# Attention of a fused token-mixing, delta-rule and mixture-of-experts kernel: ScalarE empties the first unit's turned banks, value products stand behind the third unit's scores, and the second half of the results is summed ahead of scaling

## The chip, the cores and the metric

The kernel runs on one core of one Trainium2 chip. The metric is device time in microseconds (us) of that core, as the median of several runs. Five instruction streams run side by side: PE (TensorE), ACT (ScalarE), DVE (VectorE), POOL (GpSimd) and SP (which here only issues DMAs). Each runs its own instructions in the order written and waits on semaphores for the others.

## What is computed

The program handles 16 sequences of 544 tokens (512 mixed image tokens and 32 text tokens) with 256 channels, all in fp32. A mixing einsum is followed by a delta-rule block with causal filters, and then by the block that the change touches: attention with 16 heads and a mixture of experts. Cut to what matters:

```python
def _attention(x, Wq, Wkva, Wkvb, Wo):
    q = (x @ Wq).reshape(b, t, H, D).transpose(0, 2, 1, 3)         # H = 16, D = 64
    ckv = x @ Wkva                                                 # 32 latent + 32 rope columns
    ...
    q = concatenate([q_nope, _rope(q_rope)]); k = concatenate([kv, _rope(k_rope)]); v = [kv, 0]
    att = where(causal, einsum('bhqd,bhkd->bhqk', q, k) / sqrt(D), -inf)
    y = einsum('bhqk,bhkd->bhqd', softmax(att), v)
    return y @ Wo
x = x + _attention(_rmsnorm(x, w_ln1), Wq, Wkva, Wkvb, Wo)
return x + _moe(_rmsnorm(x, w_ln2), ...)                           # 8 experts, top 2, and one shared
```

## The kernel before

The kernel has three stages, one after the other. The first two (token mixing with the delta rule, then the long filters) end some 2660 us into the span and are not touched. The third stage, `attention(i)` and `rest(i, front)` on each engine, runs over the 16 sequences i. The instruction order of each engine is written out by hand, and semaphores tie the engines together. `front` is true for all sequences but the last: between the experts of sequence i stands the front work of sequence j = i + 1 (gate, mix, norm), which ends in `x1`, the input of j's attention.

The end of `rest`: PE runs 18 expert steps (lines L1292 and L1355; 9 for each half of the tokens) into banks 6 and 7. It spreads the two norm factors of sequence j over the partitions (`spread`, L1033). DVE scales with the first (`scaled(j, 0)`, L1939), then with the second into `x1` (`scaled(j, 1)`, L1941), and then adds the second half of the expert sums to `h` (`result_half(1)`, L2168). PE turns `h` (`result_turn`, L1327) and ACT copies the turned tiles out (`result_copy`, L1689).

`attention(i)`, the head: PE computes the latent keys (L1143) into banks 0 and 1 and ACT copies them to `ck` (L1622). PE computes the values `vt` (L1148, 20 matmuls of 32 columns) into bank 2, and ACT copies those (L1624, L1625). PE then swaps the pairs of `ck` for the rotation (L1153), and for each of the eight query blocks m it runs the projection (L1164) and the swap (L1175). ACT empties each projection (L1631) and DVE rotates it (L2073, L2076, L2077).

Then come 26 score units, numbered from 0. For each, PE computes `scores` (L1127) into banks 0 and 1 or 2 and 3, DVE masks and takes the negated maximum (`top`, L2054 and L2061), ACT takes the exponential and its sum (`soften`, L1616). The weights are turned by PE into three banks in rotation (`turn`, L1210, and L1196 for the reciprocal sums). DVE (`turned_copy`, L2087) or ACT (L1646, L1643) copies each turned bank to `prT`, and PE multiplies by the values (`times_v`, L1221). 50 such slots exist, and the list `ON_ACT` says which engine empties a slot. Slots 0 and 1 belong to unit 0, slots 2 and 3 to unit 1. Scores of units 1 and 2 are issued together behind the turns of unit 0, and scores of unit 3 wait for the exponentials of unit 1. `qlast` (L2081) gathers the last tile of all query blocks for the last four units, and its signal also releases POOL's statistics of the next sequence (L2284 on), which end in a power (L2323) that PE's `stats_turn` (L1045) needs.

## Time and profile before

| | us |
|---|---|
| median of 3 runs | 6242.94 |
| lowest, highest | 6242.37, 6245.31 |
| the profiled execution, its own time | 6240.29 |
| span of its profile | 6238.2 |

The profile shows one execution. Its span is the time from the first to the last instruction, and a row's first number in a timeline is the start in that span. Engines can be busy at the same time. PEclk is the granted clock of TensorE as a share of 2.4 GHz, so 0.50 is 1.2 GHz. The third stage takes the last 3570 us of the span, and one sequence of it about 218.4 us.

### The profile page before, as it was taken

How to read it: one execution, taken by the hardware profiler on the slowest of the kernel's cores; microseconds unless marked ns; L12 is line 12 of the kernel's file. 1: busy time of each engine (PE TensorE's matmuls, PEld its weight loads, DVE VectorE, ACT ScalarE, POOL GpSimd, SP SyncE). 2: the span in 40 equal slices, each digit the busy share in tenths (PEclk: the TensorE clock that was granted, in tenths of full speed). 3: DMA queues.
4: the chain of work that ended last, by engine and by line, in shares of the span. 5: the costliest groups of instructions: out<-in, count | busy, mean ns of one | idle time of the engine just before them, and what ended most of it. 6: DMA issues, size and time to landing. Idle time of an engine off the chain costs nothing.

```text
span 6238.2 us, 95058 instructions
## 1 busy us (share of the span) xinstructions
PE 5428.3 (87%) x37976; PEld 4216.5 (68%) x37976; DVE 3498.9 (56%) x6361; ACT 2422.7 (39%) x6323; POOL 1326.8 (21%) x1031
## 2 busy tenths in 40 slices
PE   3999999999999974459899889989988998998898
PEld 2777777777777763346667667666766766676676
DVE  4444555444455530256675666667566666756664
ACT  2555555555555530123432432343243234324323
POOL 0000000000000000033442442343244234324423
PEclk7999999899999976679999999999999999999999
DMA  3111111111111037400000000000000000000000
GB/s 111 59 47 43 61 43 43 43 61 49 43 61 43 29 84 201 109 22 26 12 22 29 17 14 29 26 12 22 29 16 15 29 26 12 22 29 15 16 29 5
DMA packets 225638, 250.45 MB, mean 40 GB/s; under 512 B 77840, under 2 KB 195856, under 8 KB 222512
## 3 DMA queue, kind: packets, MB, share of 16 engines
q1 hardware_dynamic: 225200, 244.37, 12.5%
q8 instruction: 304, 4.98, 0.3%
q14 instruction: 134, 1.10, 0.1%
HBM read 162.15 MB, written 98.96 MB: 42 GB/s over the span
## 4 chain that ended last, share of the span: by engine, by line
PE 73%; DVE 14%; ACT 7%; SPq 3%; issue 2%; POOL 1%; DMA 1%; POOLq 0%; DVEq 0%; ACTq 0%
PE PS L1292 7%; PE PS L932 4%; PE PS L1355 4%; PE PS L1127 4%; PE PS L917 4%; PE PS L1210 4%; PE PS L840 3%; DVE arena L2061 3%; PE PS L1221 3%; PE PS L965 3%; PE PS L860 3%; PE PS L1164 2%; PE PS L1057 2%; ACT arena L1616 2%; PE PS L1009 2%
## 5 line engine op out<-in xcount | busy, mean ns | idle before, releaser
L1616 ACT ACTIVATE arena<-PS,arena 128x256 f32<-128x256 f32 (+4 forms) x1088 | 573.3, 543 | 390.8 <-DVE arena L2061 384.9
L2319 POOL TENSOR_SCALAR arena<-arena 128x100 f32<-128x100 f32 x17 | 8.2, 485 | 2654.9 <-DVE arena L2234 2652.4
L1889 DVE TENSOR_TENSOR arena<-arena,PS 128x512 f32<-128x512 f32 (+1 forms) x320 | 193.8, 606 | 530.7 <-PE PS L932 529.5
L1127 PE MATMUL PS<-arena 64*128 64x256 f32 (+3 forms) x2048 | 391.3, 491 | 100.3 <-ACT arena L1616 77.3
L1210 PEld LDWEIGHTS PS<-cst,arena 128*128 128x128 f32 (+1 forms) x2880 | 324.6, 145 | 191.7 <-issue 116.1
L1210 PE MATMUL PS<-cst,arena 128*128 128x128 f32 (+1 forms) x2880 | 400.5, 289 | 60.1 <-ACT arena L1616 31.7
L2061 DVE TENSOR_REDUCE arena<-PS 128x2 f32<-128x1024 f32 (+4 forms) x416 | 443.3, 1066 | 14.3
L1695 ACT ACTIVATE arena<-PS 128x272 f32<-128x272 f32 x288 | 114.5, 397 | 723.8 <-PE PS L1292 723.8
L2087 DVE COPY arena<-PS 128x512 f32<-128x512 f32 (+1 forms) x544 | 347.5, 682 | 37.2 <-PE PS L1210 35.5
L1355 PE MATMUL PS<-arena,w_wd 128*128 128x272 f32 x1152 | 332.2, 415 | 0.5 <-DVE arena L2179 0.5
L1292 PE MATMUL PS<-arena,w_wg 128*128 128x272 f32 x1152 | 324.2, 405 | 0.0
L932 PE MATMUL PS<-arena 128*128 128x128 f32 (+1 forms) x2560 | 309.8, 265 | 12.2 <-ACT arena L1494 12.2
L917 PE MATMUL PS<-arena 128*128 128x128 f32 (+1 forms) x2560 | 306.6, 264 | 8.9 <-ACT arena L1490 8.9
L1292 PE MATMUL PS<-arena,w_wu 128*128 128x272 f32 x1152 | 312.8, 394 | 0.0
L932 PEld LDWEIGHTS PS<-arena 128*128 128x128 f32 (+1 forms) x2560 | 276.4, 179 | 42.3 <-ACT arena L1494 24.9
L917 PEld LDWEIGHTS PS<-arena 128*128 128x128 f32 (+1 forms) x2560 | 278.0, 178 | 34.6 <-issue 26.5
L2303 POOL TENSOR_TENSOR arena<-arena 128x640 f32<-128x640 f32 (+9 forms) x400 | 294.1, 735 | 31.3
L1127 PEld LDWEIGHTS PS<-arena 64*128 64x128 f32 x2048 | 165.8, 201 | 183.1 <-ACT arena L1616 106.0
L2323 POOL TENSOR_TENSOR arena<-arena 128x100 f32<-128x100 f32 x17 | 278.0, 16353 | 2.8 <-POOL arena L2320 0.4
L1292 PEld LDWEIGHTS PS<-arena,w_wg 128*128 128x128 f32 x1152 | 227.4, 199 | 56.1 <-issue 7.0
L2054 DVE TENSOR_TENSOR PS<-PS,cst 128x256 f32<-128x256 f32 (+2 forms) x352 | 192.9, 548 | 128.7 <-PE PS L1127 128.1
L1164 PE MATMUL PS<-arena,w_wq 128*128 128x272 f32 x1024 | 259.6, 399 | 2.8 <-ACT arena L1631 2.8
(269 smaller groups left out, 11728.9 us busy)
## 6 DMA issues: line engine op xcount, KB each, us to landing
arena<-FT SPq DMA_DIRECT2D x17, 2560.0 KB, 9.2
arena<-x SPq DMA_DIRECT2D x16, 2048.0 KB, 7.7
FT<-arena SPq DMA_DIRECT2D x48, 512.0 KB, 3.0
TZD<-WRD SPq DMA_DIRECT2D x128, 128.0 KB, 4.9
arena<-TZD SPq DMA_DIRECT2D x16, 1024.0 KB, 4.8
FT<-arena SPq DMA_DIRECT2D x64, 256.0 KB, 3.5
arena<-VD SPq DMA_DIRECT2D x32, 320.0 KB, 5.2
arena<-hnD SPq DMA_DIRECT2D x17, 544.0 KB, 3.6
```

What stands on the lines that cost most here:

```text
L917: last = mm(PS[0:n, 4, P * hh:P * hh + n], XT[0:n, hh, 0:n], X[0:n, hh, 0:n], start=True, stop=True)
L932: last = mm(PS[0:n, 6, P * hh:P * hh + n], X[0:n, hh, 0:n], R[0:n, hh, 0:n], start=True, stop=True)
L1127: last = mm(PS[:, 2 * (n % 2) + e, w * r:w * r + w], qT[rows, m, tok(t)], kz[rows, 0:w], start=True, stop=True)
L1164: last = mm(PS[:, query_bank(m) + a, 0:HALF], wq[:, b, P * QORDER[m]:P * QORDER[m] + P], x1[:, b, cols(a)], start=b == 0, stop=b == KB - 1)
L1210: last = tr(PS[0:NT[k] if t == 4 else P, bank, P * s:P * s + P], src, ident)
L1292: last = mm(PS[:, bank, 0:HALF], w[:, e, b, :], xn[:, b, cols(a)], start=b == 0, stop=b == KB - 1)
L1355: last = mm(PS[:, 6 + m, 0:HALF], wd[:, e, P * m:P * m + P], gu[:, (n - 1) % 2, :], start=e == MOE[0], stop=e == MOE[-1])
L1616: last = A(dst, src, ACT.Exp, bias=nmax[:, t % 2, at:at + 1], accum_out=rsum[:, t % 2, at:at + 1])
L2061: RED(dst, row, AX.X, ALU.max, negate=True).then_inc(max_done.sem, 1)
L2087: CP(prT[0:n_k, q % 6, :], PS[0:n_k, TURN[q % 3], :]).then_inc(pT_v.sem, 1)
L2303: TT(q3[:, :, 0:w], q3[:, :, 0:w], q3[:, :, w:2 * w], ALU.add).then_inc(st_level.sem, 1)
L2323: TT(st4[:, :, 1, :], ms.rearrange("p (g h) -> p g h", h=GH), powers[:, 0:1].to_broadcast([P, 100]).rearrange("p (g h) -> p g h", h=GH), A ...
```

## The change

Five things move.

1. Slots 0 and 1 are emptied by ACT (`n == 0` in `ON_ACT`), ahead of unit 1's exponentials. DVE no longer copies there, and ACT waits for the last rotated query block first, because `prT` shares its place with `qraw`.
2. The values (`values()`) are computed behind the scores of unit 2, into bank 6. ACT copies them behind unit 1's exponentials, and the first `times_v` waits for them.
3. The wait for the copied results of the sequence before (`rT_done`) moves to the second query projection.
4. The `qlast` gather moves on DVE from ahead of unit 1's mask to behind unit 2's maximum.
5. `result_half(1)` stands between `scaled(j, 0)` and `scaled(j, 1)`.

```diff
-ON_ACT = [k is None or q % 4 == 3 for q, (t, b, k, n) in enumerate(SLOTS)]
+ON_ACT = [k is None or n == 0 or q % 4 == 3 for q, (t, b, k, n) in enumerate(SLOTS)]
...
                 last.then_inc(ck_ps.sem, 1)
-                pe.wait_ge(*rT_done(i, 0))
-                for t in range(T):
-                    for b in range(KB):
-                        last = mm(PS[0:NT[t], 2, NOPE * t:NOPE * t + NOPE], x1[:, b, tok(t)], wkva[:, b, 0:NOPE],
-                                  start=b == 0, stop=b == KB - 1)
-                last.then_inc(vt_ps.sem, 1)
...
                         elif m == 1:
-                            pe.wait_ge(*vt_done(i, 1))
+                            pe.wait_ge(*rT_done(i, 0))
...
+                def values():
+                    for t in range(T):
+                        for b in range(KB):
+                            last = mm(PS[0:NT[t], 6, NOPE * t:NOPE * t + NOPE], x1[:, b, tok(t)], wkva[:, b, 0:NOPE],
+                                      start=b == 0, stop=b == KB - 1)
+                    last.then_inc(vt_ps.sem, 1)
...
                     pe.wait_ge(*copied(q))
+                    if q == 0:
+                        pe.wait_ge(*vt_done(i, 1))
...
                         scores(i, 2)
+                        values()
...
-                act.wait_ge(*vt_ps(i, 1))
-                A(vt[:, 0:4, :], PS[:, 2, 0:4 * NOPE].rearrange("p (t c) -> p t c", t=4), ACT.Copy)
-                A(vt[0:LT, 4, :], PS[0:LT, 2, 4 * NOPE:5 * NOPE], ACT.Copy).then_inc(vt_done.sem, 1)
...
                 for n in range(NU + 1):
-                    if n + 1 < NU:
+                    if 0 < n < NU - 1:
                         soften(i, n + 1)
+                    if n == 0:
+                        act.wait_ge(*qT_done(i, QB))
                     for q in range(NSLOT):
                         if SLOTS[q][3] == n and ON_ACT[q]:
                             turned_copy(q)
+                    if n == 0:
+                        soften(i, 1)
+                        act.wait_ge(*vt_ps(i, 1))
+                        A(vt[:, 0:4, :], PS[:, 6, 0:4 * NOPE].rearrange("p (t c) -> p t c", t=4), ACT.Copy)
+                        A(vt[0:LT, 4, :], PS[0:LT, 6, 4 * NOPE:5 * NOPE], ACT.Copy).then_inc(vt_done.sem, 1)
...
-                dve.wait_ge(*qT_done(i, QB))
-                CP(qlast.rearrange("p (m l) -> p m l", m=QB), qT[:, :, tok(T - 1)]).then_inc(qT_done.sem, 1)
...
                     if n == 0:
                         top(i, 1)
                         top(i, 2)
+                        dve.wait_ge(*qT_done(i, QB))
+                        CP(qlast.rearrange("p (m l) -> p m l", m=QB), qT[:, :, tok(T - 1)]).then_inc(qT_done.sem, 1)
...
                 if front:
                     scaled(j, 0, hc, hn)
+                result_half(1)
+                if front:
                     scaled(j, 1, hc, x1, Wt["ln1"])
-                result_half(1)
```

The order on DVE between two sequences, before. L1939 and L1941 are the two scalings, L2168 the second result sum, and L2066 the first instruction of the rotation of `ck`:

```order
L1939 TENSOR_TENSOR arena<-arena,PS 128x512 [waits norm_bc]
...
L1941 SCALAR_TENSOR_TENSOR arena<-arena,w_ln,PS 128x512 [waits norm_bc]
L1941 SCALAR_TENSOR_TENSOR arena<-arena,w_ln,PS 128x32
L2168 TENSOR_TENSOR arena<-arena,PS 128x2x272 [waits dn_ps]
L2066 TENSOR_TENSOR arena<-arena,cst 128x544 [waits cks_ps]
```

The same place in the changed kernel, where L1947 and L1949 are the scalings, L2176 the sum and L2074 the rotation:

```order
L1947 TENSOR_TENSOR arena<-arena,PS 128x512 [waits norm_bc]
L1947 TENSOR_TENSOR arena<-arena,PS 128x32
L2176 TENSOR_TENSOR arena<-arena,PS 128x2x272 [waits dn_ps]
L1949 SCALAR_TENSOR_TENSOR arena<-arena,w_ln,PS 128x512 [waits norm_bc]
L2074 TENSOR_TENSOR arena<-arena,cst 128x544 [waits cks_ps]
```

The sum has moved ahead of the second wait for `norm_bc`.

The order on PE at the head of a sequence's attention, before (L1327 is the last of the result turns, L1143 the keys, L1148 the values, L1153 the swap of `ck`, L1164 the query projections):

```order
L1327 MATMUL PS<-cst,arena 32x128 [waits rT_done]
L1143 MATMUL PS<-arena,w_wkva 128x272 [waits norm_out]
L1143 MATMUL PS<-arena,w_wkva 128x272 x3
L1148 MATMUL PS<-w_wkva,arena 128x32 [waits rT_done]
L1148 MATMUL PS<-w_wkva,arena 128x32 x7
L1148 MATMUL PS<-w_wkva,arena 32x32 x2
L1153 MATMUL PS<-arena,cst 128x272 [waits ck_done]
L1153 MATMUL PS<-arena,cst 128x272
L1164 MATMUL PS<-arena,w_wq 128x272 x4
L1164 MATMUL PS<-arena,w_wq 128x272 [waits vt_done]
```

And in the changed kernel (L1147 is the swap, L1158 the projections):

```order
L1331 MATMUL PS<-cst,arena 32x128 [waits rT_done]
L1143 MATMUL PS<-arena,w_wkva 128x272 [waits norm_out]
L1143 MATMUL PS<-arena,w_wkva 128x272 x3
L1147 MATMUL PS<-arena,cst 128x272 [waits ck_done]
L1147 MATMUL PS<-arena,cst 128x272
L1158 MATMUL PS<-arena,w_wq 128x272 x4
L1158 MATMUL PS<-arena,w_wq 128x272 [waits rT_done]
```

The ten value matmuls are gone from between the keys and the swap.

The order on ACT at the first units, before (L1631 empties the last query block, L1616 is the exponential, 128x128 for unit 1 and 128x256 for units 2 and 3, L1646 empties slot 3):

```order
L1631 ACTIVATE arena<-PS 128x544 [waits qT_done,q_ps]
L1616 ACTIVATE arena<-PS,arena 128x128 [waits max_done]
L1616 ACTIVATE arena<-PS,arena 128x128 x7
L1616 ACTIVATE arena<-PS,arena 128x256 [waits max_done]
L1616 ACTIVATE arena<-PS,arena 128x256 x3
L1646 ACTIVATE arena<-PS 128x512 [waits pT_ps]
```

And in the changed kernel (L1632 the query block, L1647 the slots, L1620 the exponentials, L1660 and L1661 the value copies):

```order
L1632 ACTIVATE arena<-PS 128x544 [waits qT_done,q_ps]
L1647 ACTIVATE arena<-PS 128x512 [waits pT_ps,qT_done]
L1647 ACTIVATE arena<-PS 128x512 [waits pT_ps]
L1620 ACTIVATE arena<-PS,arena 128x128 [waits max_done]
L1620 ACTIVATE arena<-PS,arena 128x128 x7
L1660 ACTIVATE arena<-PS 128x128 [waits vt_ps]
L1661 ACTIVATE arena<-PS 32x32
L1620 ACTIVATE arena<-PS,arena 128x256 [waits max_done]
L1620 ACTIVATE arena<-PS,arena 128x256 x3
L1647 ACTIVATE arena<-PS 128x512 [waits pT_ps]
```

Slots 0 and 1 now stand ahead of unit 1's exponentials, and the two value copies between those of unit 1 and unit 2.

## Rows read from the trace of the kernel before

**Rows 1.** The page: the shares of the engines in the chain that ended last.

```profile
PE 73%; DVE 14%; ACT 7%; SPq 3%; issue 2%; POOL 1%; DMA 1%; POOLq 0%; DVEq 0%; ACTq 0%
```

**Rows 2.** The chain, 3222 to 3240: start us, us, engine, tensor, line, count.

```profile
3224.95 0.29 DVE arena L2081
3225.24 1.20 DVE arena L2087 x2
3226.44 1.15 DVE PS L2054
...
3231.83 2.08 PE PS L1127 x8
3233.91 1.90 PE PS L1210 x8
3235.80 1.01 PE PS L1221 x16
3236.82 1.68 PE PS L1127 x8
```

**Rows 3.** Timeline between two sequences: start us, us, engine, line, operation [idle before it].

```profile
3188.80 1.72 DVE L1941 SCALAR_TENSOR_TENSOR arena<-arena,w_ln,PS 128x512 f32<-128x512 f32 x4 [1.74 <-PE PS L1033]
3190.44 0.71 DVE L2168 TENSOR_TENSOR arena<-arena,PS 128x544 f32<-128x544 f32 x1
...
3191.21 1.31 PE L1327 MATMUL PS<-cst,arena 128*128 128x128 f32 x10 [2.45 <-DVE arena L2168]
...
3192.36 2.00 PE L1143 MATMUL PS<-arena,w_wkva 128*128 128x272 f32 x8
...
3194.19 2.11 PE L1148 MATMUL PS<-w_wkva,arena 128*128 128x32 f32 x20
3194.39 0.62 ACT L1622 ACTIVATE arena<-PS 128x544 f32<-128x544 f32 x1 [1.27 <-PE PS L1143]
...
3196.23 1.19 PE L1153 MATMUL PS<-arena,cst 128*128 128x272 f32 x4
```

**Rows 4.** Timeline of PE's scores, units 0, 1 with 2, and 3.

```profile
3213.44 1.16 PE L1127 MATMUL PS<-arena 64*128 64x128 f32 x16
...
3224.97 2.03 PE L1127 MATMUL PS<-arena 64*128 64x128 f32 x24 [1.30 <-DVE arena L2077]
...
3231.83 2.08 PE L1127 MATMUL PS<-arena 64*128 64x256 f32 x8 [4.83 <-ACT arena L1616]
```

**Rows 5.** Timeline: PE some 10 us later, and behind its idle time at 3296.

```profile
3241.04 1.13 PE L1127 MATMUL PS<-arena 64*128 64x256 f32 x8
...
3242.10 1.09 PE L1210 MATMUL PS<-cst,arena 128*128 128x128 f32 x8
...
3298.09 3.38 PE L1210 MATMUL PS<-cst,arena 128*128 128x128 f32 x20 [1.98 <-ACT arena L1616]
```

**Rows 6.** Windows: length, busy (count) of PE, PEld, DVE, ACT, POOL, then PEclk.

```profile
2794.00:2796.00 2.00, 2.00 (x37) 1.41 (x40) 1.03 (x4) 1.96 (x8) 1.82 (x3) 0.92 0.00 0
...
3300.00:3302.00 2.00, 2.00 (x19) 1.35 (x22) 1.14 (x3) 0.60 (x1) 0.00 (x0) 0.50 0.03 8
...
3344.00:3346.00 2.00, 2.00 (x10) 2.00 (x10) 2.00 (x3) 0.35 (x1) 2.00 (x2) 0.50 0.00 0
```

**Rows 7.** Timeline: unit 3's scores in sequence 0, unit 4's mask in sequences 0 and 2.

```profile
2790.03 2.08 PE L1127 MATMUL PS<-arena 64*128 64x256 f32 x8 [4.83 <-ACT arena L1616]
...
2795.84 0.70 DVE L2054 TENSOR_TENSOR PS<-PS,cst 128x512 f32<-128x512 f32 x1 [0.97 <-PE PS L1127]
...
3238.55 0.70 DVE L2054 TENSOR_TENSOR PS<-PS,cst 128x512 f32<-128x512 f32 x1 [1.88 <-PE PS L1127]
```

**Rows 8.** Timeline: POOL's last statistic, and PE's turns that need it.

```profile
3277.34 16.35 POOL L2323 TENSOR_TENSOR arena<-arena 128x100 f32<-128x100 f32 x1
...
3312.12 0.74 PE L1045 MATMUL PS<-cst,arena 128*60 128x128 f32 x5
```

**Rows 9.** Window over sequence 0's head, columns as in rows 6.

```profile
2745.60:2783.20 37.60, 34.91 (x154) 27.68 (x154) 27.95 (x35) 8.76 (x27) 0.00 (x0) 0.86 0.00 1
```

## The prediction, on record before the changed kernel ran

> **What bounds the kernel now.** I read the page first. In the chain that ended last, PE holds 73% of the span and DVE 14% [rows 1]. So a sequence is paced mostly by PE, and the question is where PE stands idle or is slowed in the stretches that the change touches. The change touches two of them in each sequence: the seam (end of the experts to the first query projection) and the first four score units. So I read the timelines there, in sequence 2, and the chain over the second one.
>
> At the seam [rows 3] the reader is to see that PE stands idle 2.45 us ahead of the result turns (L1327), until the result sum L2168 ends at 3191.15. DVE itself had been idle 1.74 us just before L1941, waiting for the spread. Behind the turns come the keys at 3192.36, the values at 3194.19 and the swap at 3196.23, although ACT had `ck` ready at 3194.39 + 0.62 = 3195.01.
>
> At the first units [rows 2, 4] PE is done with the scores of units 1 and 2 at 3227.00 and then idles 4.83 us, until unit 1's exponentials end. In this time the chain runs over DVE: the `qlast` gather 0.29, the two bank copies 1.20, mask, maximum, then ACT. Behind the gap the chain is on PE, and its matmuls are slow: eight of unit 3's scores take 2.08 us where eight of the same form take 1.13 some 10 us later, and eight turns take 1.90 where they later take 1.09 [rows 2, 5]. That is the lower level of the clock, 1.2 GHz, behind an idle stretch.
>
> **The change part by part.**
>
> *A, the result sum ahead of the second scaling.* DVE waited 1.74 us before L1941, so it was free at 3187.06. The sum takes 0.71 [rows 3] and needs PE's last expert products. These stand ahead of the spread that released L1941 at 3188.80. They fit the hole, which leaves 1.03 us for a late start. PE can then turn the results right behind the spread, at about 3188.8, in 1.31 us, to 3190.1. The keys need `x1`, which L1941 finishes at 3188.80 + 1.72 = 3190.52. So the keys start near 3190.6 where they started at 3192.36: 1.75 us gained. The next thing late is L1941 itself. ACT's result copies follow the turns and must be through before its copy of `ck`. They had 3194.39 - 3191.21 = 3.2 us for this and get about 3.8. There are 15 such seams: 15 x 1.75 = 26.3 us.
>
> *B, the values out of the head.* The swap waits for `ck`, not for the values. Keys at t, ACT's copy at t + 2.03, done at t + 2.65, swap at t + 2.7, where it stood at t + 3.87 (3196.23 - 3192.36) [rows 3]. This gains 1.16 us, and PE now idles 0.7 us there. The wait for the copied results is over long before the second projection. 16 x 1.16 = 18.6 us. DVE and ACT are driven by PE in the whole head, so they shift with it.
>
> The 2.11 us of value matmuls [rows 3] now stand behind the scores of unit 2, in the 4.83 us that PE idles [rows 4]. They are covered with some 2.5 us to spare. Without this cover they would cost their full 2.11 a sequence, 34 us in all.
>
> *C, DVE freed ahead of unit 1's mask.* The chain suggests 0.29 + 1.20 = 1.49 us [rows 2]. But the mask also needs unit 1's scores. These start at 3224.97 and sixteen such matmuls took 1.16 us for unit 0 [rows 4], so they end at 3226.13. The mask can start near 3226.2 where the chain has it at 3226.44. I take 0.2 us: 16 x 0.2 = 3.2 us. The bounds are 0 and the full 1.49. The gather moves into the hole on DVE ahead of unit 3's scores. ACT's two bank copies, if they cost what DVE's did (1.20), lie in a time when ACT waits for the maximum of unit 1 anyway, which DVE ends some 2.6 us later. The two value copies, of 160 columns together, stand on ACT between unit 1's and unit 2's exponentials, and I put them at less than one bank copy, 0.6 us. Unit 3's scores are released before them, and unit 4's scores stand on PE behind unit 3's scores, two turns and the first value products, over 2.8 us even at the full clock. So they are covered.
>
> POOL is the queue behind the moved gather. Its statistics start some 6 us later, behind two masks and two maxima. They ended at 3277.34 + 16.35 = 3293.69, and PE's turns needed them at 3312.12 [rows 8]. Of these 18.4 us, 6 and at most 4 of the attention's own gain go, and 8 us of slack are left.
>
> *D, the clock behind the gap.* PE's idle time of 4.83 us is split: 2.1 us of values, then 2.5 us idle. If the clock stays at its upper level, unit 3's scores fall from 2.08 to 1.13, the two turns from 1.90 to 1.09, the value products from 1.01 to about 0.6, unit 4's scores from 1.68 to 1.13 [rows 2, 5]. That is 2.7 us on the chain to unit 4's mask. DVE's own path there (mask, maximum, a copy) is about as long as PE's at the full clock, so I count 2.6 us as the upper bound. The lower bound is 0. Against the full gain speak two rows. PE idled only 1.98 us ahead of the turns at 3298, and the clock stood at 0.50 at 3300 to 3302 [rows 5, 6]. And at 3344 to 3346 PE is busy all the time, with matmuls of 32 columns as the values are, and the clock stands at 0.50 [rows 6]. So I expect the clock to fall still, but for less time or at another moment. How much that gives, one row tells: in sequence 0 the clock was back sooner (0.92 at 2794 to 2796 [rows 6]), and unit 4's mask came 5.81 us behind unit 3's scores instead of 6.72 [rows 7], 0.9 us. I take half of that, 0.5 us: 16 x 0.5 = 8 us.
>
> The Trainium skill ("TensorE: Matmul & The Clock Gate", Part 1: The HAM clock gate) says that the throttled state is the default and that activity releases it. Read so, work put into the idle stretch speaks for the upper level and for rival 1. The rows at 3300 and 3344 are what keeps me from it.
>
> *The sum.* 26.3 + 18.6 + 3.2 + 8 = 56.1 us. The profiled execution took 6240.29 us, so 6184.2. The median of the runs stands 2.65 us above it: **6187 us**.
>
> **The rivals.**
>
> 1. *The clock stays up behind the gap.* For it: PE's idle stretch halves. Against it: the two rows above. D is then 2.6 x 16 = 41.6 us, and the time 6242.9 - (26.3 + 18.6 + 3.2 + 41.6) = 6153 us.
>
> 2. *One of A and B is swallowed.* For B: a head that some other engine paces, such as DVE's rotations or ACT. Against: in the 32.6 us from the keys to unit 1's scores the only idle time of PE that the rows name is 1.30 us, at the very end [rows 4]. For A: the last expert products come later than L1941's release. Against: 1.03 us of room. The time with B gone is 6187 + 18.6 = 6206, with A gone 6213.
>
> 3. *Slower: the clock falls in the head.* The head now has two short idle times of PE, about 0.5 us before the keys and 0.7 behind them, close together. In sequence 0 the mean clock of the head was 0.86 and it took 37.6 us [rows 9], against 3224.97 - 3192.36 = 32.6 us in sequence 2 [rows 3, 4]: 4.9 us for such a fall. That exceeds A + B + C + D = 3.6 us, and 1.3 x 16 = 21 us of loss give 6264. It decides from a fall that costs over 3.6 us in every sequence. Against: before the change PE idled 2.45 us at this place with no fall from sequence 2 on, and now it idles less.
>
> 4. *No change.* The changed instructions do what they say, but another stretch gives the time back, such as the seam of the next sequence or a clock fall elsewhere that moves. It would need to take all of 56 us, 3.5 us a sequence: 6243.
>
> The Trainium skill ("SBUF — State Buffer", Who interferes with whom) says that a VectorE instruction with two SBUF inputs and a GpSimd instruction that reads SBUF block each other. By it POOL's later start could cost DVE something. Its statistics end near 3300 instead of 3293.69, before DVE's work on the attention's result begins, so the sum would stay as it is.
>
> **How the numbers follow.** The forecast, with D anywhere from 0 to 1.2 us a sequence (6195 to 6176), gets 0.62; rival 1, with D above that, 0.18; rival 2 0.12; rival 3 0.03; no change 0.05. A range from 6153 to 6207 takes in the forecast, most of rival 1 and half of rival 2. The forecast's own range is 6172 to 6197. A measurement of this kernel tells a difference of about 0.2%, here 12.5 us, from none. Faster by more than that are the forecast and rivals 1 and 2: 0.92. Within it: 0.05. Slower: 0.03.
>
> **What the profile of the changed kernel would show.** A: PE's idle time ahead of the result turns near zero, a new one of about 0.5 us ahead of the keys, with L1949 as its releaser, and the sum L2176 without a wait on its path. B: the swap L1147 2.7 us behind the keys, and a head of some 31.4 us. C: the mask about 1.2 us behind the start of unit 1's scores, and unit 3's scores 6.7 us behind it, instead of 6.86. D: PEclk over the first 10 us behind the gap, and unit 4's mask between 4.1 us (full clock) and 6.7 us (as before) behind unit 3's scores. I would be wrong if the head is not shorter, if the gap behind the values doesn't release PE where it did, or if PEclk is down in stretches where it was up.

## The result and the profile after

| | us |
|---|---|
| kernel before, median of 20 runs | 6239.87 (6234.75 to 6247.54) |
| changed kernel, median of 20 runs | 6224.55 (6181.8 to 6239.32) |
| ratio after to before | 0.995 (95%: 0.9936 to 0.9965) |
| the profiled execution of the changed kernel | 6239.1, span 6237.3 |

The median fell by 15 us where 56 were forecast, and 6224.55 lies above the range. The 20 times of the changed kernel lie in two groups with nothing between: nine from 6181.8 to 6188.6 (middle 6185.4) and eleven from 6223.0 to 6239.3 (middle 6232.0). The forecast was 6187. The median says mostly how many runs fell in which group. The mean granted clock of a run goes with its group: 0.910 to 0.912 in the nine, 0.902 to 0.905 in the eleven. The question is what parts the two groups. The profiled execution is one of the upper group.

The page of the changed kernel, engines and chain:

```profile
PE 5481.1 (88%) x37976; PEld 4248.8 (68%) x37976; DVE 3483.5 (56%) x6329; ACT 2437.5 (39%) x6355; POOL 1327.9 (21%) x1031
...
PE 73%; DVE 14%; ACT 7%; SPq 3%; issue 2%; POOL 1%; DMA 1%; POOLq 0%; DVEq 0%; ACTq 0%
```

And the same line of the kernel before:

```profile
PE 5428.3 (87%) x37976; PEld 4216.5 (68%) x37976; DVE 3498.9 (56%) x6361; ACT 2422.7 (39%) x6323; POOL 1326.8 (21%) x1031
```

The chain has the shares that it had [rows 1]. But PE is busy 52.8 us longer (5481.1 - 5428.3) with the same 37976 rows of the trace (each fp32 matmul of the code stands in it twice, so that x20 in a row are ten matmuls), in a span that is 0.9 us shorter. So PE's idle time fell by nearly what was forecast, and its matmuls became slower by as much.

**The seam.** Timeline of the changed kernel between two sequences, answering to [rows 3]:

```profile
4936.38 1.39 PE L1033 MATMUL PS<-cst,arena 128*128 128x128 f32 x10
4936.58 0.72 DVE L2176 TENSOR_TENSOR arena<-arena,PS 128x544 f32<-128x544 f32 x1 [0.52 <-PE PS L1359]
4937.70 1.31 PE L1331 MATMUL PS<-cst,arena 128*128 128x128 f32 x10
4937.81 1.72 DVE L1949 SCALAR_TENSOR_TENSOR arena<-arena,w_ln,PS 128x512 f32<-128x512 f32 x4 [0.50 <-PE PS L1033]
4939.58 2.10 PE L1143 MATMUL PS<-arena,w_wkva 128*128 128x272 f32 x8 [0.57 <-DVE arena L1949]
4941.72 0.62 ACT L1626 ACTIVATE arena<-PS 128x544 f32<-128x544 f32 x1 [2.11 <-PE PS L1143]
4942.40 1.18 PE L1147 MATMUL PS<-arena,cst 128*128 128x272 f32 x4 [0.71 <-ACT arena L1626]
```

Here the order and the waits are as forecast. The sum L2176 waits for the last expert products and fits the hole, the turns follow the spread without a wait (2.45 us of idle time before), the keys wait 0.57 us for L1949, and the swap stands 4942.40 - 4939.58 = 2.82 us behind the keys instead of 3.87.

**The first units.** Timelines of PE and DVE, answering to [rows 4, 7]:

```profile
4971.13 2.03 PE L1127 MATMUL PS<-arena 64*128 64x128 f32 x24 [1.30 <-DVE arena L2085]
4973.09 2.21 PE L1180 MATMUL PS<-w_wkva,arena 128*128 128x32 f32 x20
4977.82 1.93 PE L1127 MATMUL PS<-arena 64*128 64x256 f32 x8 [2.52 <-ACT arena L1620]
4979.68 1.92 PE L1211 MATMUL PS<-cst,arena 128*128 128x128 f32 x8
...
4982.11 1.13 PE L1127 MATMUL PS<-arena 64*128 64x256 f32 x8
...
4983.29 0.70 DVE L2062 TENSOR_TENSOR PS<-PS,cst 128x512 f32<-128x512 f32 x1 [0.78 <-PE PS L1127]
```

The values take 2.21 of the 4.83 us and 2.52 stay idle. The head, from keys to unit 1's scores, is 4971.13 - 4939.58 = 31.55 us instead of 32.61. Unit 3's scores stand 6.69 us behind them instead of 6.86. The clock does fall behind the gap (1.93 us for unit 3's scores, 1.92 for the turns), but it is back at unit 4's scores (1.13 instead of 1.68). Unit 4's mask comes 4983.29 - 4977.82 = 5.47 us behind unit 3's scores, where it was 6.72.

**The rest of the sequence.** All of this is gained within 50 us of the keys, and yet the keys of the next sequence stand 218.45 us behind, as before. Windows of the changed kernel: one whole sequence, then its four stretches (attention to L1265; to the gate logits; to the spread of the expert weights L1318; to the next keys). Columns as in [rows 6], then DMA share and GB/s:

```profile
4939.60:5158.05 218.45, 202.52 (x1442) 149.48 (x1442) 142.47 (x236) 78.16 (x218) 81.80 (x64) 0.94 0.06 21
...
4939.60:5049.40 109.80, 98.18 (x949) 67.86 (x949) 81.71 (x122) 53.19 (x167) 64.36 (x50) 0.97 0.02 6
5049.40:5075.20 25.80, 25.80 (x115) 19.17 (x115) 4.58 (x9) 4.96 (x8) 1.17 (x1) 0.93 0.07 23
5075.20:5086.30 11.10, 9.81 (x67) 7.40 (x66) 5.99 (x23) 3.85 (x8) 0.00 (x0) 0.85 0.17 52
5086.30:5158.05 71.75, 68.74 (x317) 55.06 (x317) 50.20 (x82) 16.15 (x37) 16.27 (x13) 0.90 0.11 39
```

The same five windows of the kernel before:

```profile
4503.10:4721.50 218.40, 198.98 (x1444) 147.46 (x1443) 143.44 (x238) 77.26 (x217) 81.71 (x64) 0.95 0.06 21
4503.10:4615.40 112.30, 99.08 (x950) 68.12 (x948) 82.73 (x124) 52.99 (x168) 64.27 (x50) 0.95 0.02 6
4615.40:4639.60 24.20, 24.18 (x115) 18.28 (x115) 4.58 (x9) 5.00 (x8) 1.17 (x1) 1.00 0.08 24
4639.60:4649.00 9.40, 8.14 (x63) 6.54 (x62) 5.99 (x23) 3.75 (x7) 0.00 (x0) 1.00 0.20 59
4649.00:4721.50 72.50, 67.58 (x317) 54.52 (x318) 50.14 (x82) 15.53 (x35) 16.27 (x13) 0.93 0.11 39
```

PE's idle time (length less busy) went from 19.4 to 15.9 us a sequence, a little more than the 3.1 us that A, B and C were forecast to take out. Its busy time went from 199.0 to 202.5. The attention is 2.5 us shorter. The next two stretches, which the change does not touch, are 1.6 and 1.7 us longer, and their clock fell from 1.00 to 0.93 and 0.85. The last is shorter by 0.75 only, at a mean clock of 0.90 instead of 0.93, though A was forecast to take 1.75 us out of it.

The sequence of the kernel before that is shown is one of two kinds, which mostly take turns. In the others (sequences 3, 5, 7, 9, 12 and 14) the fall at the turns of the last unit is missing, and a fall behind the squares' means stands in its place. The first two stretches are then 110.9 and 25.9 us long, with the same sum. The next sequence of the kernel before, its second stretch, and the place of the fall in sequence 3:

```profile
4832.40:4858.30 25.90, 25.90 (x116) 19.41 (x116) 4.58 (x9) 4.96 (x8) 1.17 (x1) 0.93 0.07 22
...
3535.00 3.77 PE L1057 MATMUL PS<-arena,w_g 128*128 128x272 f32 x8
```

Against this kind the second stretch of the changed kernel is no longer, and its attention is 1.1 us shorter instead of 2.5. What the changed kernel has more than either kind is the sum of the falls: the last unit's turns and the squares in every sequence, the gate logits besides, and a longer fall around the spreading of the expert weights, against a shorter one behind the gap. By the clock's record in the two traces TensorE stood at 0.50 for 20.5 us in each of sequences 2 to 14 before and for 27.3 us in the changed kernel. Half of these 6.8 us is 3.4 of the 3.5 us that PE was busy longer.

Which instructions meet the lower level, the timeline shows. The changed kernel, behind the matmuls that take the squares' means (x20), and at the gate logits:

```profile
5060.63 2.16 PE L1022 MATMUL PS<-cst,arena 128*128 128x1 f32 x20
5062.72 3.42 PE L1057 MATMUL PS<-arena,w_g 128*128 128x272 f32 x8
...
5075.21 2.24 PE L1282 MATMUL PS<-w_wgate,arena 128*128 128x8 f32 x19
...
5077.36 2.00 PE L1071 MATMUL PS<-arena 128*32 128x272 f32 x13
```

The kernel before, in the same places of the first kind of sequence:

```profile
4626.67 2.16 PE L1022 MATMUL PS<-cst,arena 128*128 128x1 f32 x20
4628.76 2.10 PE L1057 MATMUL PS<-arena,w_g 128*128 128x272 f32 x8
...
4641.64 1.08 PE L1071 MATMUL PS<-arena 128*32 128x272 f32 x13
```

PE is not idle at all here, and the same instructions follow the same instructions. Yet the x8 behind the squares took 3.42 us instead of 2.10, and the x13 behind the logits 2.00 instead of 1.08. So the clock falls here in the one sequence and not in the other, though PE was busy without a pause ahead of it in both. Behind the squares the kernel before does the same in its other kind of sequence (3.77 us). At the logits it does so in none of sequences 1 to 14.

### The profile page after: what moved, and what is told of

It is laid out like the page before. It is cut to its first block, busy times and chain, and to the rows that moved or that the text cites. A ratio compares the mean times of both kernels' runs of the same rounds, so it can differ in the third digit from the quotient of the medians.

```text
span 6237.3 us, 95090 instructions
## 1 busy us (share of the span) xinstructions
PE 5481.1 (88%) x37976; PEld 4248.8 (68%) x37976; DVE 3483.5 (56%) x6329; ACT 2437.5 (39%) x6355; POOL 1327.9 (21%) x1031
## 4 chain that ended last, share of the span: by engine, by line
PE 73%; DVE 14%; ACT 7%; SPq 3%; issue 2%; POOL 1%; DMA 1%; POOLq 0%; DVEq 0%; ACTq 0%
PE PS L1296 8%; PE PS L932 4%; PE PS L1359 4%; PE PS L1211 4%; PE PS L1127 4%; PE PS L917 4%; PE PS L840 3%; DVE arena L2069 3%; PE PS L1224 3%; PE PS L965 3%; PE PS L860 3%; PE PS L1057 2%; PE PS L1158 2%; ACT arena L1620 2%; PE PS L1009 2%
## 5 line engine op out<-in xcount | busy, mean ns | idle before, releaser
L1620 ACT ACTIVATE arena<-PS,arena 128x256 f32<-128x256 f32 (+4 forms) x1088 | 573.4, 540 | 316.0 <-DVE arena L2069 310.2
L1211 PEld LDWEIGHTS PS<-cst,arena 128*128 128x128 f32 (+1 forms) x2880 | 344.5, 151 | 187.9 <-issue 126.2
L1211 PE MATMUL PS<-cst,arena 128*128 128x128 f32 (+1 forms) x2880 | 413.8, 297 | 60.4 <-ACT arena L1620 31.9
L2093 DVE COPY arena<-PS 128x512 f32<-128x512 f32 (+1 forms) x512 | 329.6, 682 | 48.6 <-PE PS L1211 47.5
L1296 PE MATMUL PS<-arena,w_wg 128*128 128x272 f32 x1152 | 337.0, 418 | 0.0
L1296 PE MATMUL PS<-arena,w_wu 128*128 128x272 f32 x1152 | 325.7, 407 | 0.0
L1296 PEld LDWEIGHTS PS<-arena,w_wu 128*128 128x128 f32 x1152 | 229.1, 199 | 50.5
L1158 PE MATMUL PS<-arena,w_wq 128*128 128x272 f32 x1024 | 259.2, 399 | 3.1 <-ACT arena L1632 3.1
```

Source lines behind the costliest of these rows:

```text
L1158: last = mm(PS[:, query_bank(m) + a, 0:HALF], wq[:, b, P * QORDER[m]:P * QORDER[m] + P], x1[:, b, cols(a)], start=b == 0, stop=b == KB - 1)
L1211: last = tr(PS[0:NT[k] if t == 4 else P, bank, P * s:P * s + P], src, ident)
L1296: last = mm(PS[:, bank, 0:HALF], w[:, e, b, :], xn[:, b, cols(a)], start=b == 0, stop=b == KB - 1)
L1620: last = A(dst, src, ACT.Exp, bias=nmax[:, t % 2, at:at + 1], accum_out=rsum[:, t % 2, at:at + 1])
L2093: CP(prT[0:n_k, q % 6, :], PS[0:n_k, TURN[q % 3], :]).then_inc(pT_v.sem, 1)
```

## The experiments

Two theories stood at the start, and the expectations name them. **Theory P** (pattern): each part gains what it was forecast to, and the loss is TensorE's clock alone. Where in a sequence it falls depends on how the sequence as a whole lies in time, so any small shift, a gain or a loss, can move, add or remove a fall far from the edit. **Theory W** (an own cost): one of the moved pieces costs something in its own right, such as ACT's longer way through the first units or POOL's later start, and the two groups have another cause. Each table's kernels ran on one chip, and each ratio is to the kernel before on that chip.

### The changed kernel once more, and its three parts alone

The first kernel is the changed one, unedited. The others are the kernel before with one part of the change. Part A:

```diff
                     scaled(j, 0, hc, hn)
-                    scaled(j, 1, hc, x1, Wt["ln1"])
                 result_half(1)
+                if front:
+                    scaled(j, 1, hc, x1, Wt["ln1"])
```

Part B is the move of the values, their copies and the wait for the copied results, all as in the change, with slots 0 and 1 still on DVE. Part C is the rest:

```diff
-ON_ACT = [k is None or q % 4 == 3 for q, (t, b, k, n) in enumerate(SLOTS)]
+ON_ACT = [k is None or n == 0 or q % 4 == 3 for q, (t, b, k, n) in enumerate(SLOTS)]
...
-                dve.wait_ge(*qT_done(i, QB))
-                CP(qlast.rearrange("p (m l) -> p m l", m=QB), qT[:, :, tok(T - 1)]).then_inc(qT_done.sem, 1)
...
                         top(i, 2)
+                        dve.wait_ge(*qT_done(i, QB))
+                        CP(qlast.rearrange("p (m l) -> p m l", m=QB), qT[:, :, tok(T - 1)]).then_inc(qT_done.sem, 1)
```

The changed kernel again:

> The changed kernel, unchanged, once more. Theory P (the gains of A, B and C stand where they were forecast, but what the clock of TensorE does between them depends on when a sequence comes, and gives them back in some runs): the times fall in two groups again, near 6185 and near 6223 to 6239 us, with nothing between, and a run of the first group shows the sequences about 215.0 us apart, one of the second 218.45. Theory W (the change has a cost of its own, such as POOL's later start or ACT's extra copies): one and the same cost in every run, so the times lie close together.

A alone:

> The kernel before with part A alone (the second result sum between the two scalings). Theory W, where the parts add up: 15 x 1.75 = 26 us faster than before, 0.996. Theory P: the sequences may stay 218.45 us apart as in the kernel before, with more stretches at the lower clock, and then the time hardly moves (within 10 us), or they settle at about 215.0 and the kernel is some 50 us faster; 26 us is the least likely.

B alone:

> The kernel before with part B alone (the value products and their copies behind the scores of unit 2). Theory W: 16 x 1.06 to 1.16 = 17 to 19 us faster, 0.997. Theory P: the head is 1.1 us shorter in every sequence, and yet the sequences stay 218.45 us apart and the time moves by less than 10 us, or they settle at about 215.0 and it falls by 50.

C alone:

> The kernel before with part C alone (slots 0 and 1 emptied by ACT, the gather of the last tile behind unit 2's maximum, so POOL starts its statistics some 6 us later). Forecast of C: 0.2 us a sequence, 3 us in all. Theory W with a cost in this part: slower than before, by up to 50 us. Theory P: no change that can be measured, 0.998 to 1.002.

| kernel | median us (lowest to highest, runs) | ratio (95%) |
|---|---|---|
| before | 6245.28 (6233.8 to 6250.35, 23) | |
| changed, again | 6186.28 (6179.61 to 6232.54, 6) | 0.9928 (0.9902 to 0.9955) |
| A alone | 6258.89 (6251.56 to 6262.61, 11) | 1.002 (1.0011 to 1.0029) |
| B alone | 6284.96 (6278.45 to 6289.44, 5) | 1.0065 (1.0053 to 1.0077) |
| C alone | 6238.41 (6235.44 to 6246.41, 11) | 0.9994 (0.9986 to 1.0003) |

The changed kernel shows its two groups again: four times from 6179.6 to 6186.3, two at 6228.2 and 6232.5. The profiled one is 6232.54, and it holds a sequence of 215.0 us besides the later ones of 218.45. No run of the lower group was profiled, so this one sequence stands for it here. Windows of its sequences 1 and 3, then of the stretch from L1265 to the spread of the expert weights in each:

```profile
2964.90:3179.90 215.00, 199.07 (x1441) 147.08 (x1441) 142.29 (x236) 78.14 (x218) 81.72 (x64) 0.95 0.06 22
3396.70:3618.70 222.00, 206.05 (x1442) 151.56 (x1442) 142.45 (x236) 78.22 (x218) 81.77 (x64) 0.92 0.06 21
3075.74:3109.35 33.61, 32.32 (x177) 24.82 (x177) 10.57 (x32) 8.76 (x15) 1.17 (x1) 1.00 0.10 34
3506.43:3546.50 40.07, 38.81 (x177) 28.70 (x177) 10.54 (x32) 8.77 (x15) 1.17 (x1) 0.83 0.08 28
```

PE idles 215.00 - 199.07 = 15.93 us in the one and 15.95 in the other. The 7 us between them are busy time alone, and 6.5 of them lie in the stretch with the squares and the logits. In the sequence of 215.00 us the clock stood at 0.50 for 20.5 us, as long as in the kernel before, and PE was busy as long as there (199.07 and 198.98). So its whole gain is idle time. From sequence 5 on this run has distances of 218.6 to 218.4 us. If all 16 sequences took 215.0, the kernel would be 16 x 3.45 = 55 us faster than at 218.45, which is where the lower group lies, and it is the forecast. The gap tells what D was worth in it. Unit 3's scores and unit 4's mask in the sequence of 215.00 us:

```profile
3003.38 2.08 PE L1127 MATMUL PS<-arena 64*128 64x256 f32 x8 [2.52 <-ACT arena L1620]
...
3009.74 0.70 DVE L2062 TENSOR_TENSOR PS<-PS,cst 128x512 f32<-128x512 f32 x1 [1.52 <-PE PS L1127]
```

The mask comes 6.36 us behind the scores, where it was 6.72 before and 5.47 in the upper group. So D gave 0.36 us in this sequence (forecast 0.5), and 1.25 in those that lost it again elsewhere.

A alone and B alone, each forecast to gain, are slower than before. Both theories missed that: theory P had expected the time within 10 us or some 50 us faster, with sequences of 218.45 or 215.0 us. Windows of two sequences of A alone:

```profile
4285.70:4502.22 216.52, 199.03 (x1441) 147.30 (x1441) 143.46 (x238) 77.13 (x216) 81.61 (x64) 0.95 0.06 22
4502.22:4726.02 223.80, 206.29 (x1441) 152.01 (x1441) 143.67 (x238) 77.15 (x216) 81.58 (x64) 0.92 0.06 21
```

The two alternate through most of the run. In the first, 1.93 us are gained on 218.45. In the second 7.26 us of busy time come on top, at equal idle time (17.5). B alone has 221.87 us in most sequences. It has the falls behind the squares in all of sequences 1 to 14 and at the logits in 13 of them, and one of its falls is new altogether. Timeline of B alone at the seam:

```profile
4743.83 2.23 PE L1331 MATMUL PS<-cst,arena 128*128 128x128 f32 x10 [2.45 <-DVE arena L2173]
4745.85 2.80 PE L1143 MATMUL PS<-arena,w_wkva 128*128 128x272 f32 x8
```

Before, behind the very same 2.45 us of idle time, the turns took 1.31 and the keys 2.00 [rows 3]. This is rival 3's place, a fall in the head (in 13 of the 14), and it eats most of the 1.16 us: the head takes 32.25 us where it took 32.61, and the turns ahead of it take 0.92 more. C alone changes nothing that can be measured, and its sequences are 218.45 us apart, though 12 of the 14 have the fall behind the squares: there it stands in place of the one at the last unit's turns, and the clock is at 0.50 for 20.5 us as before. So it is the sum of the falls that counts, not the one at the squares by itself. C's timeline has POOL's power at 4808.31, 90.4 us behind the keys of 4717.95, where it stood 85.0 us behind them (4588.09 - 4503.12). It ends at 4824.67, and PE's turns L1045 start at 4836.16:

```profile
4808.31 16.36 POOL L2327 TENSOR_TENSOR arena<-arena 128x100 f32<-128x100 f32 x1
...
4836.16 0.74 PE L1045 MATMUL PS<-cst,arena 128*60 128x128 f32 x5
```

So POOL's later start costs nothing that shows. The parts do not add: +14, +40 and -7 us alone (by the medians; the last is not clear of noise), -59 together where the run falls into its lower group. W cannot say this, since no part costs idle time. But P is so far only read from traces.

### Before, A, B and the whole change with most of the falls filled

If the loss is the clock's alone, then with its falls mostly gone A and B must give their forecast. To this end matmuls whose results nobody reads were put into PE's idle stretches (ahead of the waits named in the code), and the two narrow groups were made 32 columns wide. Nothing is left out, and the outputs are the same. The kernel before so edited:

```diff
-                        last = mm(PS[0:NT[t], bank, t:t + 1], sq[:, b, tok(t)], K["mean"][:, 0:1],
+                        last = mm(PS[0:NT[t], bank, 32 * t:32 * t + 32], sq[:, b, tok(t)], K["mean"][:, 0:32],
...
+                    if n == NU - 2:
+                        for _ in range(4):
+                            mm(PS[:, 7, 0:HALF], K["mean"], x1[:, 0, cols(0)], start=True, stop=True)
...
                         scores(i, 2)
+                        for _ in range(9):
+                            mm(PS[:, 7, 0:HALF], K["mean"], x1[:, 0, cols(0)], start=True, stop=True)
...
-                        last = mm(PS[0:NT[t], 6, E * t:E * t + E], xn[:, b, tok(t)], wgate[:, b, :],
+                        last = mm(PS[0:NT[t], 6, 32 * t:32 * t + 32].rearrange("p (a e) -> p a e", a=4), xn[:, b, tok(t)],
+                                  wgate[:, b, :].rearrange("p (a e) -> p a e", a=1).to_broadcast([P, 4, E]),
...
                 last.then_inc(cT_ps.sem, 1)
+                for _ in range(3):
+                    mm(PS[:, 2, HALF:HALF + 240], K["mean"], xn[:, 0, 0:240], start=True, stop=True)
...
                     if r:
+                        for _ in range(4):
+                            mm(PS[:, 3, HALF:HALF + 240], K["mean"], xn[:, 0, 0:240], start=True, stop=True)
...
+                mm(PS[:, 3, HALF:HALF + 240], K["mean"], xn[:, 0, 0:240], start=True, stop=True)
                 pe.wait_ge(*cb_act(i, 3))
...
+                for _ in range(4):
+                    mm(PS[:, 3, 0:HALF], K["mean"], xn[:, 0, cols(0)], start=True, stop=True)
                 pe.wait_ge(*res_done(i, 2))
...
```

What is cut at the end are DVE's reads of the widened results.

In the changed kernel and in B's, 4 and 5 stand behind the values in place of the 9, since these fill part of the gap themselves. In the changed kernel and in A's the four at the seam are left away, since the idle time there is gone. Before:

> The kernel before, with TensorE kept at work wherever its clock fell: matmuls that nobody reads in the idle stretches (behind the scores of unit 2, ahead of the turns of the last unit, around the spreading of the expert weights, ahead of the result turns), and 32 moving columns where the squares had 1 and the gate logits 8 (the same result is read from every 32nd column, or from the first 8). Theory P: the half-clock stretches of 20.4 us in a sequence mostly go, and the kernel is 60 to 110 us faster, 0.982 to 0.990, with one group of times. Theory W says nothing of it; if the clock's falls cost nothing, the time stays.

A:

> The same additions with part A alone. Alone and without them A made the kernel 13 us slower. Theory P: here it gains its 15 x 1.7 = 25 us against the kernel before with the same additions. Theory W (A itself costs): it is slower than that one.

B:

> The same additions with part B alone, which made the kernel 40 us slower without them. Theory P: here it gains 16 x 1.1 = 17 us against the kernel before with the same additions. Theory W (B itself costs): it is slower than that one by tens of us.

The whole change:

> The same additions in the changed kernel (less in the gap, none ahead of the result turns, which are idle no more). Theory P: with the falls gone the gains add up as forecast, so it is 15 x 1.75 + 16 x 1.3 = 40 to 50 us faster than the kernel before with the same additions. Theory W: the change's own cost stays, and the two differ by less than 20 us.

| kernel with additions | median us (lowest to highest, runs) | ratio (95%) | undisturbed sequence, us |
|---|---|---|---|
| before (6246.33 without additions) | 6182.76 (6181.14 to 6184.18, 4) | 0.9899 (0.9883 to 0.9916) | 213.87 |
| A | 6153.49 (6150.97 to 6156.95, 4) | 0.9854 (0.9839 to 0.9868) | 212.20 |
| B | 6164.91 (6159.38 to 6168.5, 4) | 0.9871 (0.9856 to 0.9886) | 212.72 |
| whole change | 6128.76 (6124.74 to 6130.3, 4) | 0.9813 (0.9798 to 0.9827) | 210.86 |

The last column is read from windows over whole sequences in which the clock stood at 1.00. The additions did not take all falls away: such a sequence occurs in the four traces 3, 2, 2 and 1 times among sequences 1 to 14, and on the mean the clock still stood at 0.50 for 4.4 to 5.6 us of a sequence (20.5 without additions). One of each; before with additions:

```profile
4689.47:4903.34 213.87, 203.25 (x1493) 150.34 (x1492) 144.49 (x238) 77.38 (x216) 82.60 (x64) 1.00 0.06 22
```

A with additions:

```profile
4458.83:4671.03 212.20, 201.41 (x1483) 148.91 (x1483) 144.59 (x238) 77.36 (x216) 82.61 (x64) 1.00 0.07 22
```

B with additions:

```profile
3813.68:4026.40 212.72, 201.68 (x1485) 148.74 (x1484) 144.50 (x238) 77.22 (x216) 82.58 (x64) 1.00 0.07 22
```

The whole change with additions:

```profile
3599.78:3810.63 210.85, 199.38 (x1473) 146.90 (x1473) 143.39 (x236) 78.29 (x218) 82.64 (x64) 1.00 0.07 22
```

Now the parts add, in the undisturbed sequences and nearly so in the medians. A gives 213.87 - 212.20 = 1.67 us a sequence (forecast 1.75), B gives 213.87 - 212.72 = 1.15 (forecast 1.16), and of the whole 213.87 - 210.86 = 3.01, 0.19 are left for C (forecast 0.2), which was not run with the additions by itself. In the medians A is worth 29.3 us, B 17.9, and the change 54.0. That is a little more than the 48 us that A, B and C were forecast to sum to, and more than the 40 to 50 us expected. W falls: the same A that made the kernel 14 us slower makes it 29 faster once most of the falls are gone. The same column prices the falls: 218.45 - 213.87 = 4.6 us a sequence before, 218.45 - 210.86 = 7.6 in the upper group and 215.0 - 210.86 = 4.1 in a sequence of 215.0 us (estimates, since they take the additions to cost nothing else). The changed kernel with additions, 6128.76 us, is the fastest here and beats both kernels.

### A small loss, and each half of the additions

P also says that a small *loss* must be able to cost far more than itself. Two matmuls of 272 columns whose result is overwritten were put ahead of the keys, 0.92 us a sequence or 15 us in all if nothing else moved:

```diff
                 pe.wait_ge(*norm_out(i, 2))
+                for _ in range(2):
+                    mm(PS[:, 0, 0:HALF], wkva[:, 0, :], x1[:, 0, cols(0)], start=True, stop=True)
```

The kernel before with them:

> The kernel before with two matmuls more on PE ahead of the keys, 0.46 us each, whose result is overwritten: 0.92 us of pure work on the path of every sequence. If time adds up: 16 x 0.92 = 15 us slower, 1.0024. Theory P (the distance of the sequences settles at a value that the clock's falls allow): the time stays within 5 us because the sequences stay 218.45 us apart, or it jumps by 25 to 55 us to another distance (220.2 or 221.9).

The changed kernel with them:

> The changed kernel with the same two matmuls. If time adds up: each group of its times 15 us later, near 6201 and 6246. Theory P: the sequences are again 215.0 or 218.45 us apart, the times near 6185 to 6190 and 6225 to 6240 as without the two matmuls, only the share of the two may differ.

The other two kernels are the changed one with one half of the additions. First the 32 columns in the squares and the logits alone, then the unread matmuls alone:

> The changed kernel with 32 moving columns in the squares and gate logits, and no added matmuls. Theory P: the two falls at the squares and the gate logits, which are in the 218.45 us sequences of the changed kernel and not in those 215.0 us apart, go, and with them the later group of times: all near 6170 to 6190. If the falls there were only a companion of something else, the times still fall in two groups, with one near 6225 to 6240.

> The changed kernel with the added matmuls in the idle stretches, but the narrow squares and logits as they were. Theory P: the falls in the gap and at the expert weights go, the ones at the squares and logits can stay, so it lands between the changed kernel and the one with both additions (6129): 6130 to 6185.

| kernel | median us (lowest to highest, runs) | ratio (95%) |
|---|---|---|
| before | 6243.15 (6237.68 to 6249.6, 9) | |
| before, two matmuls more | 6276.62 (6270.98 to 6282.41, 5) | 1.0052 (1.004 to 1.0065) |
| changed, two matmuls more | 6262.88 (6259.53 to 6268.73, 5) | 1.0032 (1.0019 to 1.0044) |
| changed, 32 columns | 6182.23 (6179.7 to 6185.12, 4) | 0.9902 (0.9889 to 0.9916) |
| changed, unread matmuls | 6154.58 (6149.97 to 6159.67, 4) | 0.9856 (0.9841 to 0.9871) |

Fifteen us of work cost 33 us in the kernel before, and some 77 us (6262.88 - 6186) in the changed kernel against its lower group, which makes it slower than before. The 33 us are a jump of the size that P allowed. For the changed kernel both expectations missed: P had its two groups stay near 6185 and 6235, adding up had them near 6201 and 6246, and it has one group, above all of these. That a small edit can cost several times itself holds, and P could not say where the falls would land. Windows of the changed kernel with two matmuls more, sequence 1 and a later one:

```profile
2967.39:3182.41 215.02, 199.11 (x1447) 147.38 (x1446) 142.31 (x236) 78.07 (x217) 81.66 (x64) 0.96 0.06 22
...
4510.25:4732.12 221.87, 205.96 (x1447) 151.63 (x1446) 142.49 (x236) 78.07 (x217) 81.64 (x64) 0.92 0.06 21
```

Once more 15.91 us of idle time in both, and 6.85 us between them in busy time.

The 32 columns alone leave one group, the lower. Timeline of that kernel at the squares and the logits:

```profile
4593.05 2.21 PE L1022 MATMUL PS<-cst,arena 128*128 128x32 f32 x20
4595.19 2.10 PE L1057 MATMUL PS<-arena,w_g 128*128 128x272 f32 x8
...
4606.03 2.18 PE L1282 MATMUL PS<-w_wgate,arena 128*128 128x32 f32 x19
...
4608.09 1.08 PE L1071 MATMUL PS<-arena 128*32 128x272 f32 x13
```

And its window over a whole sequence:

```profile
4901.14:5116.18 215.04, 199.15 (x1442) 147.16 (x1442) 142.29 (x236) 78.05 (x218) 81.66 (x64) 0.95 0.06 22
```

The ten matmuls took 2.21 us instead of 2.16. The sequences from 4 on are 215.03 to 215.11 us apart, in place of 218.45, with the clock at 0.50 for 20.5 us and no fall behind the squares or at the logits. This is what was expected if these falls part the two groups, and it is weaker than it looks. Four times in the lower group are no rare draw where 13 of 26 runs of the unedited kernel fell there. And 32 columns do not keep the clock up. Sequence 2 of the same run, behind the widened squares:

```profile
3302.88 3.67 PE L1057 MATMUL PS<-arena,w_g 128*128 128x272 f32 x8
```

The four kernels with both additions, widened too, have that fall in 4, 5, 8 and 2 of 14 sequences. So it is not shown that the narrow matmuls bring the falls on. The widening also shifts the sequence a little in time, and a version that has the shift without the width was not run. The unread matmuls alone gain more (6154.6), and keep the fall behind the squares in 5 of 14 sequences, where the changed kernel with both additions has it in 2.

## Why the prediction was wrong

- **A, 1.75 us a sequence:** right in size. Idle times, releasers and order at the seam are as forecast, and with the falls gone A measured 1.67.
- **B, 1.16:** right in size. The head is 1.06 us shorter in the trace (the swap stands 2.82 us behind the keys, forecast 2.7), and with the falls gone B measured 1.15. The values are covered in the gap.
- **C, 0.2:** 0.17 in the trace (6.86 to 6.69), and 0.19 by difference in the sequences with additions.
- **D, 0.5 (0 to 1.2):** 0.36 us in the sequence of 215.0 us. In the upper group it was 1.25 at its place, just above the upper end of the forecast's own span: the clock falls behind the gap still, but is back sooner. D was read as a gain of this one stretch. The clock of the rest of the sequence belonged to the same term.
- **The step that failed** is one that the sum leaves unsaid, that the rest of the sequence keeps its clock. PE's idle time fell by 3.5 us a sequence, a little more than the 3.1 of A, B and C. In the upper group the time at the lower clock grew from 20.5 to 27.3 us a sequence, and PE's busy time by 3.5 us, which takes all of it back. In the one sequence of 215.0 us it was 20.5 us as before, and a run of the lower group had the mean clock of the kernel before (0.911). There the forecast of 6187 came true (6185.4).
- **Rival 4** described this ("a clock fall elsewhere that moves") and asked for 3.5 us a sequence. That is the 3.5 us by which PE's busy time grew in the upper group. It had a chance of 0.05, and 11 of the 20 runs went its way.
- **The reading that misled** is that of one sequence. The prediction took from the window at 3344 [rows 6] that the clock falls with PE busy all the time. But PE had idled 1.29, 1.67 and 0.72 us ahead of the matmuls there, and the clock had fallen before the window began. The fall with PE busy throughout was in the same trace one sequence later (3.77 us at 3535.00), and it comes and goes from one sequence to the next. That row raises the question where else a shifted sequence could fall.
- **Rivals 1 to 3:** in the profiled run the clock did not stay up, neither A nor B was swallowed, and no fall came in the head of the changed kernel. In B alone one did come, so rival 3 was a real mechanism at a real place, beside the added falls at the squares and the logits.

The Trainium skill ("TensorE: Matmul & The Clock Gate", HAM oscillation — how this bites in real kernels) tells of a kernel that drops to the lower level at every wait between its bursts of matmuls. The fall behind the gap at 4977.82, with 2.52 us of idle time ahead of it, agrees. The falls at 5063 and 5077 stand where PE idled not at all, and the turns behind 2.45 us of idle time took 1.31 us in one kernel and 2.23 in the other. So in this kernel a fall needs no wait, and a wait of 2.45 us does not always bring one. The same title's Part 1 was cited in the prediction for rival 1. The additions bear it out in part: work in the idle stretches brought the time at 0.50 from 20.5 to some 5 us a sequence, and single sequences to 1.00.

What stays open: why a sequence that is repeated settles at 215.04, 218.45 or 221.87 us, which are evenly spaced, what makes the clock fall behind the squares in one sequence and not in the next, and what sends one run of the same kernel to the first and another to the second. The run that is profiled with both distances leaves 215.0 us in sequence 2 without any difference in its instructions.

## What to carry to other kernels

When a periodic kernel's clock falls several times a period, as here, a gain of 1 to 2 us per period is not a gain until the granted clock of the whole period has been compared, over more than one period. Look at PE's idle time and busy time apart: if idle time fell as planned and busy time rose for the same instructions, the edit did what it was meant to, and the clock is the next thing to work on. Measure small edits on a version in which the falls have been filled or removed. Here the parts added up there, and that version was the fastest anyway.

## What the runs showed of the hardware

- The granted clock fell with PE busy throughout: over the 25.80 us from 5049.40 busy 25.80 and 0.93. The kernel before has 1.00 for the same instructions in one sequence and 0.93 in the next.
- A sequence that does the same work with the same idle time (15.9 us) took 215.0, 218.5 or 221.9 us, in one run.
- 0.92 us of matmuls a sequence cost 33 us in 16 sequences of one kernel, and some 77 in the other against its lower group.
- The squares' ten matmuls took 2.16 us with one column and 2.21 with 32. The first 19 of the logits' 20 rows took 2.14 us with 8 columns where the clock stood at 1.00, and 2.18 with 32. The clock fell behind 32 columns too (3.67 us at 3302.88).
- Unread matmuls in idle stretches (16 a sequence in the code, 32 rows of the trace) took the changed kernel from 6186 or 6232 to 6155 us, and with the 32 columns to 6129.
